# Hidden-layer weight chunks moved through ScalarE's DMA queue with two buffers, and the order of ScalarE's high parts and activations

## The edit

Chunk loads and stores leave SyncE: chunks 0 and 1 are loaded by SyncE at the start into two buffers, and ScalarE issues the other loads (between two GELUs of a tile) and all stores. GpSimd sums into the two buffers in turn. The second buffer and `junk` lie where `w_ring` comes later, so SyncE waits for the checks before it loads `w_ring`. Chunk 0 is stored and checked before the end of stage one. ScalarE's and GpSimd's loops over tiles are unrolled. In stage three, for three of the seven products, the four high parts are made ahead of the four activations in place of by turns.

```diff
+        comb1 = sb("comb1", [P, 8, HALF], F32, before_ring)
+        junk = sb("junk", [P, STORED * HALF], BF16, before_ring)
+        before_ring.close()
         w_ring = sb("w_ring", [P, W_RING, KB // 2, HALF], F32R)
...
-        comb = sb("comb", [P, 8, HALF], F32, one)
+        comb = [sb("comb0", [P, 8, HALF], F32, one), comb1]
...
# SyncE
-            load_chunk(0)
+            for c in range(2):
+                sp.dma_start(comb[c][:, A11:A11 + 3, :], hid_d[c, :, 0:3, :]).then_inc(comb_loaded[c % 2], 16)
+                sp.dma_start(comb[c][:, A21, :], hid_d[c, :, 3, :]).then_inc(comb_loaded[c % 2], 16)
...
-            store_chunk(0, 0, 0)
-            load_chunk(1)
             sp.dma_start(fc2_raw[:, :, :], fc2_w).then_inc(s["fc2_loaded"], 16)
...
                 if more:
                     load_x(t + 1)
-                    store_chunk(layer, k, t + 1)
...
-            with sp.Fori(0, 3) as t:
-                cond2_tile(t, 0, t + 1, True)
-                load_chunk(t + 2)
-            with sp.Fori(3, TILES - 2) as t:
-                cond2_tile(t, 1, t - 3, True)
-                load_chunk(t + 2)
-            cond2_tile(TILES - 2, 1, KB - 1, True)
+            with sp.Fori(0, TILES - 1) as t:
+                cond2_tile(t, True)
...
             sp.wait_ge(s["comb_stored"], 16 * CHUNKS)
+            sp.wait_ge(s["comb_checked"], CHUNKS)
+            sp.wait_ge(s["low_step"], HEAD + W_PIECES)
             for j in range(W_RING):
                 load_w(0, j)
...
# GpSimd
-                pool.wait_ge(s["comb_loaded"], 32 * (c + 1))
+                pool.wait_ge(comb_loaded[c % 2], 32 * (c // 2 + 1))
+                w = comb[c % 2]
...
-            with pool.Fori(0, TILES - 1) as t:
-                cond2_tile(t, True)
-            cond2_tile(TILES - 1, False)
+            for t in range(TILES):
+                cond2_tile(t, t < TILES - 1)
...
# ScalarE
-            def check_chunk(c):
+            def load_chunk(c):
+                act.wait_ge(s["comb_stored"], 16 * (c - 1))
+                act.wait_ge(s["comb_checked"], c - 1)
+                act.dma_start(comb[c % 2][:, A11:A11 + 3, :], hid_d[c, :, 0:3, :]).then_inc(comb_loaded[c % 2], 16)
+                act.dma_start(comb[c % 2][:, A21, :], hid_d[c, :, 3, :]).then_inc(comb_loaded[c % 2], 16)
+
+            def finish_chunk(c):
                 act.wait_ge(s["comb_made"], 4 * (c + 1))
-                if not is_first(c):
+                layer, k = divmod(c, KB)
+                if c:
+                    act.wait_ge(s["comb_stored"], 16 * c)
+                act.dma_start(hid_scratch[layer, :, :, k, :].rearrange("s p c -> p s c"), comb[c % 2][:, 0:STORED, :]).then_inc(s["comb_stored"], 16)
...
+            finish_chunk(0)
             act.wait_ge(s["att_t_out"], B)
             act.sem_inc(s["phase1_over"], 1)
             act.wait_ge(s["phase1_over"], 4)
             act.wait_ge(s["ffn_loaded"], 16 * B)
-            check_chunk(0)

             def cond2_tile(t):
                 for m in range(KH):
+                    if m == 3 and t + 2 < CHUNKS:
+                        load_chunk(t + 2)
...
-            with act.Fori(0, W_PIECES) as t:
+            for t in range(TILES):
                 cond2_tile(t)
-                check_chunk(t + 1)
-                check_piece(t)
-            cond2_tile(TILES - 2)
-            check_chunk(TILES - 1)
-            cond2_tile(TILES - 1)
+                if t < TILES - 1:
+                    finish_chunk(t + 1)
+                if t < W_PIECES:
+                    check_piece(t)
...
                 for m in range(KB):
                     high(pair, o + P3, m)
+                for m in range(KB):
                     act.wait_ge(s["c21_ready"], KB * run + m + 1)
                     gelu("c21", 1, m, x_blk[:, at["c21"], m], "x21_ready")
                 for m in range(KB):
                     high(pair, o + PRODUCTS, m)
+                for m in range(KB):
                     act.wait_ge(s["c22_ready"], KB * run + m + 1)
                     gelu("c22", 1, m, x_blk[:, at["c22"], m], "x22_ready")
                 for m in range(KB):
                     high(pair, o + PRODUCTS + 1, m)
+                for m in range(KB):
                     act.wait_ge(s["c12_ready"], HEAD + KB * run + m + 1)
                     gelu("c12", 0, m, x_blk[:, at["c12"], m], "x12_ready")
```

More of the change, by code:

```diff
@@ L129, in build @@
         xa_hi, xa_lo = yc_hi[:, 0], yc_lo[:, 0]
+        before_ring = ExitStack()
+        comb1 = sb("comb1", [P, 8, HALF], F32, before_ring)
+        junk = sb("junk", [P, STORED * HALF], BF16, before_ring)
+        before_ring.close()
         w_ring = sb("w_ring", [P, W_RING, KB // 2, HALF], F32R)
@@ L145, in build @@
                 unit_mm raw_ready hi_ready act_ready y_ready y_stored
-                comb_loaded comb_made comb_checked comb_stored low_step bits_max bits_summed flag_ready
+                comb_made comb_checked comb_stored low_step bits_max bits_summed flag_ready
                 yc_loaded yc_hi yc_split resid2_loaded sil_ready prod_ready in_mm h_mm w3_part out_mm
@@ L151, in build @@
             s[name] = sem(name)
+        comb_loaded = [sem(f"comb_loaded_{i}") for i in range(2)]
         w_loaded = [sem(f"w_loaded_{i}") for i in range(W_RING)]
@@ L205, in build @@
         x1 = sb("x1", [P, KD, T], F32, one)
-        comb = sb("comb", [P, 8, HALF], F32, one)
+        comb = [sb("comb0", [P, 8, HALF], F32, one), comb1]
         one.close()
         two = ExitStack()
-        junk = sb("junk", [P, STORED * HALF], BF16, two)
         fc2_raw = sb("fc2_raw", [P, KH, SHARED], F32, two)
@@ L325, in _ @@
             load_front(2)
-            def load_chunk(c):
-                if not is_first(c):
[L329 to L338, removed]
-            load_chunk(0)
+            for c in range(2):
+                sp.dma_start(comb[c][:, A11:A11 + 3, :], hid_d[c, :, 0:3, :]).then_inc(comb_loaded[c % 2], 16)
+                sp.dma_start(comb[c][:, A21, :], hid_d[c, :, 3, :]).then_inc(comb_loaded[c % 2], 16)
             store_ffn(0)
@@ L391, in load_x, with cond2_tile @@
                 sp.dma_start(xa[:, :, :], x1_scratch[:, :, bass.ds(t * TW, TW)]).then_inc(s["xa_loaded"], 16)
-            def cond2_tile(t, layer, k, more):
+            def cond2_tile(t, more):
                 if not is_first(t):
@@ L438, in _ @@
             sp.wait_ge(s["comb_stored"], 16 * CHUNKS)
+            sp.wait_ge(s["comb_checked"], CHUNKS)
+            sp.wait_ge(s["low_step"], HEAD + W_PIECES)
             for j in range(W_RING):
                 load_w(0, j)
-            cond2_tile(TILES - 1, None, None, False)
+            cond2_tile(TILES - 1, False)
             load_y(1)
@@ L546, in combine @@
                         pool.wait_ge(s["comb_made"], 4 * c + i)
-                    nc.gpsimd.tensor_tensor(comb[:, out, :], comb[:, in0, :], comb[:, in1, :], op).then_inc(s["comb_made"], 1)
+                    nc.gpsimd.tensor_tensor(w[:, out, :], w[:, in0, :], w[:, in1, :], op).then_inc(s["comb_made"], 1)
             all_iterations(pool, iteration)
@@ L558, in cond2_tile @@
                 pool.wait_ge(s["expert_loaded"], 16 * BT * (t + 1))
-                pool.wait_ge(s["unit_mm"], HEAD + (KH + KD) * t)
+                if t:
+                    pool.wait_ge(s["unit_mm"], HEAD + (KH + KD) * t)
                 settle(pool, "pool_settled")
@@ L656, in low_halves @@
                 return w.bitcast(U16).rearrange("p (n h) -> p n h", h=2)[:, :, 0]
-            def check_chunk(c):
-                act.wait_ge(s["comb_made"], 4 * (c + 1))
-                if not is_first(c):
+            def load_chunk(c):
[4 more added lines that the diff above has]
+            def finish_chunk(c):
+                act.wait_ge(s["comb_made"], 4 * (c + 1))
+                layer, k = divmod(c, KB)
+                if c:
+                    act.wait_ge(s["comb_stored"], 16 * c)
+                act.dma_start(hid_scratch[layer, :, :, k, :].rearrange("s p c -> p s c"), comb[c % 2][:, 0:STORED, :]).then_inc(s["comb_stored"], 16)
+                if c:
                     act.wait_ge(s["comb_checked"], c)
+                if c > 1:
                     act.wait_ge(s["low_step"], HEAD + c - 1)
-                nc.scalar.activation(junk[:, :], low_halves(comb[:, 0:STORED, :].rearrange("p s c -> p (s c)")), ACT.Copy,
-                                     accum_out=low_sums[:, bass.ds(c, 1)]).then_inc(s["comb_checked"], 1)
+                nc.scalar.activation(junk[:, :], low_halves(comb[c % 2][:, 0:STORED, :].rearrange("p s c -> p (s c)")), ACT.Copy,
+                                     accum_out=low_sums[:, c:c + 1]).then_inc(s["comb_checked"], 1)
             def check_piece(t):
                 act.wait_ge(s["comb_checked"], t + 2)
-                nc.scalar.activation(junk[:, 0:PIECE], low_halves(ffn_w[:, bass.ds(t * PIECE, PIECE)]), ACT.Copy,
```

(4 more changed lines are left out.)

## The computation

```python
x = x + attn(cond(x, itok_B_0_8))                     # x: 16 x 256 x 256
def cond2(x, indices):                                 # 256 -> 1024 -> 192 shared + 64 of the expert
    h = gelu(einsum('bnd,hd->bnh', x, fc1_w) + fc1_b)
    shared = einsum('bnh,sh->bns', h, fc2_w) + fc2_b
    expert_x = einsum('bnh,bph->bnp', h, experts_w[indices]) + experts_b[indices][:, None, :]
    return concatenate([shared, expert_x], -1)
def ffn(x):                                            # ternary weights, one scale per output
    h = silu(tlin(x, w1)) * tlin(x, w2)
    h = gelu(tlin(h, h1)); h = gelu(tlin(h, h2))       # 1024 x 1024 each
    return tlin(h, w3)
x = x + ffn(cond2(x, itok_B_0_15))
```

## Where the time went without the edit

| what | value |
|---|---|
| time, median of 3 runs | 1268.65 us (1268.19 to 1270.12) |
| profiled execution: its own time, its span | 1268.22 us, 1266.4 us |
| busy over the span: PE, DVE, ACT, POOL | 91%, 63%, 47%, 17% |
| 396 to 438 us (first tile of stage two): PE busy, granted clock | 27.30 of 42 us, 0.72 |
| 494 to 522 us (one tile): PE busy, DVE busy, clock | 24.69 and 13.64 of 28 us, 0.94 |
| 635 to 793 us (first pair of stage three): PE busy, clock | 151.89 of 158 us, 1.00 |
| matmuls of L1467 with high and with low parts: mean ns of one, idle before them in all | 394 and 390, 13.7 us |
| 112 matmuls of L1467 in the chain of waits, from 725.77 us | 25.74 us, 230 ns each |
| ACT junk<-comb, one | 3192 ns |
| starts of DVE x_blk L1085 in the chain of waits | 698.98, 701.58, 704.19 us |
| expert load starts in the chain of waits, five tiles | 447.81, 475.86, 503.90, 531.88, 560.10 us |
| DMA issue to landing: hid_scratch<-comb (1792 KB), comb<-in_hid_d (768 KB) | 6.2, 4.5 us |

### One profiled run, no edit

One profiled execution on the slowest core, in us unless ns is written; L12 is line 12 of the kernel. 1 busy time (PEld: TensorE's weight loads), 2 busy tenths in 40 slices (PEclk: granted clock), 3 DMA queues, 4 the chain that ended last, 5 costly groups with the idle time before them and its releaser, 6 DMA issues.

```text
span 1266.4 us, 19216 instructions
## 1 busy us (share of the span) xinstructions
PE 1154.4 (91%) x6178; PEld 907.5 (72%) x6178; DVE 803.9 (63%) x1440; ACT 601.0 (47%) x994; POOL 214.6 (17%) x266
## 2 busy tenths in 40 slices
PE   4799999999985798788799999999999999999997
PEld 3577777777754687677688686886868868688785
DVE  2767777777742754454458585685856867567674
ACT  1355565646452343333255455555445554455543
POOL 1243333333322333444100000000000000000000
PEclk9999999999988798988899999999999999999999
DMA  3322222222214344444623352143421434213420
GB/s 97 99 60 79 75 74 77 68 79 70 80 48 150 117 165 150 157 141 141 224 67 130 120 167 101 50 150 116 165 83 50 149 128 154 93 40 132 133 83 34
DMA packets 71163, 135.96 MB, mean 107 GB/s; under 512 B 14272, under 2 KB 32592, under 8 KB 71120
## 3 DMA queue, kind: packets, MB, share of 16 engines
q1 hardware_dynamic: 71120, 135.46, 32.7%
HBM read 107.65 MB, written 30.41 MB: 109 GB/s over the span
## 4 chain that ended last, share of the span: by engine, by line
PE 52%; DVE 16%; issue 9%; DMA 7%; SPq 6%; ACT 5%; POOL 5%; DVEq 0%; POOLq 0%; ACTq 0%
PE bank L1467 17%; PE bank L1429 9%; ACT op_hi L733 5%; DVE op_lo L1032 4%; DMA hid_scratch<-comb 3%; PE bank L1217 3%; POOL comb L547 3%; PE bank L1198 3%; SPq L381 3%; PE bank L1275 2%; PE bank L1479 2%; DVE neg_max L857 2%; PE bank L1238 2%; PE bank L1180 2%; PE bank L1201 2%
## 5 line engine op out<-in xcount | busy, mean ns | idle before, releaser
L1467 PE MATMUL bank<-op_hi,w_ring 128*128 128x512 f32 x896 | 352.8, 394 | 13.7 <-DVE x_blk L1093 7.9
L1467 PE MATMUL bank<-op_lo,w_ring 128*128 128x512 f32 x896 | 349.1, 390 | 0.0
L1032 DVE TENSOR_TENSOR op_lo<-x_blk,op_hi 128x512 fp32r<-128x512 f32 x288 | 194.2, 686 | 120.7 <-ACT op_hi L733 120.7
L1467 PEld LDWEIGHTS bank<-op_hi,w_ring 128*128 128x128 f32 x896 | 168.1, 188 | 62.2 <-DVE x_blk L1089 13.4
L733 ACT ACTIVATE op_hi<-x_blk 128x512 fp32r<-128x512 f32 x288 | 170.7, 621 | 77.0 <-PE bank L1467 62.0
L1467 PEld LDWEIGHTS bank<-op_lo,w_ring 128*128 128x128 f32 x896 | 168.3, 188 | 34.1
L857 DVE TENSOR_REDUCE neg_max<-bank 128x2 f32<-128x512 f32 (+1 forms) x192 | 125.9, 685 | 54.6 <-PE bank L1201 53.6
L599 ACT ACTIVATE p<-bank 128x512 f32<-128x512 f32 x192 | 111.2, 598 | 70.8 <-PE bank L1217 67.3
L757 ACT ACTIVATE x_blk<-x_blk,scales 128x512 f32<-128x512 f32 x96 | 69.5, 724 | 136.5 <-DVE x_blk L1085 49.5
L1429 PE MATMUL bank<-tile_hi,ffn_w 128*128 128x512 f32 x256 | 101.5, 396 | 0.0
L1429 PE MATMUL bank<-tile_lo,ffn_w 128*128 128x512 f32 x256 | 101.5, 396 | 0.0
(11 more groups left out here) (128 smaller groups left out, 1981.3 us busy)
## 6 DMA issues: line engine op xcount, KB each, us to landing
w_ring<-hid_scratch SPq DMA_DIRECT2D x112, 512.0 KB, 4.7
hid_scratch<-comb SPq DMA_DIRECT2D x8, 1792.0 KB, 6.2
comb<-in_hid_d SPq DMA_DIRECT2D x8, 768.0 KB, 4.5
xt<-in_x_t SPq DMA_DIRECT2D x16, 256.0 KB
xtok<-in_x_tok SPq DMA_DIRECT2D x16, 256.0 KB
resid<-in_x_t SPq DMA_DIRECT2D x16, 256.0 KB, 3.1
x_scratch<-x SPq DMA_DIRECT2D x16, 256.0 KB, 2.6
tile_in<-x_scratch SPq DMA_DIRECT2D x8, 512.0 KB, 4.1
```

The lines of the kernel that those rows point to most:

```text
L1032: nc.vector.tensor_tensor(op_lo[:, o % OP_RING, k], x_blk[:, operand_home(o), k], op_hi[:, o % OP_RING, k].bitcast(F32), ALU.subtract).the ...
L1467: last = mm(banks[first_bank + m][:, :], w, read(v[:, q % OP_RING, k, :]), start=k == 0 and v is op_hi and i not in (P2, P3), stop=k == KB ...
```

## Forecast, written ahead of the run

TensorE was taken to set the pace nearly everywhere, with the change acting where it waits. 1268.65 - 21 (six tiles) - 9 (first tile) - 18 (feed-forward stage) + 1 (second chunk's load) = 1222 us, range 1205 to 1241.

## On the chip

Run time went down by 5.1%.

The changed kernel takes 1204.62 us (median of 4 runs, 1201.95 to 1206.03) against 1269.2 us before (4 runs): a ratio of 0.9489, 95% interval 0.9469 to 0.9509. The profiled execution has a span of 1200.2 us and is the fastest of the four.

A forecast was written before the change was run, and what follows sets the result against it.

The forecast's parts named there:

- -21 (six tiles of stage two): Middle stage: expert loads go out about 6 us earlier; 3.5 us kept for each of six tiles, 21 us.
- -9 (its first tile): First tile of the middle stage: fc2 weights no longer land behind a store and a chunk load, 9 us.
- -18 (stage three): Feed-forward stage: high parts ahead cut the 2.6 us link, against 1.84 us of matmuls; 18 us gained.
- +1 (stage one): Start of the kernel: loading a second chunk there may cost 1 us.
- the mechanism in stage three: Feed-forward stage: product, VectorE's sum, GELU, high part, low part repeat every 2.6 us; high parts ahead cut this link.
- most of the 23.5 us of waits go: Feed-forward stage: of TensorE's listed waits for VectorE, 23.5 us, 18 us go once the link is cut.
- the last tile, forecast to keep its wait: Last tile of the middle stage: no gain, since SyncE still waits for the last store there.
- the 3.7 us a tile of waiting should go: Middle stage: with stores and chunk loads off SyncE, TensorE's 3.7 us wait per tile for expert weights disappears.
- what I had counted on the other side only: Middle stage: GpSimd's earlier work runs into VectorE's activation splits, a low part taking 1.63 instead of 0.69 us.
- The fear that GpSimd would come to lie over the splits: Middle stage: GpSimd over six of eight splits, fc2 delayed 7 us a tile, about 1284 us; slower 0.03.

## Review

### Why the prediction was wrong

The forecast was 1222 us with a range from 1205 to 1241, as a sum of -21 (six tiles of stage two), -9 (its first tile), -18 (stage three) and +1 (stage one). The measured time is 1204.6 us, just under the range. The direction was right, and so was the mechanism in stage three; but that term was sized at 18 us and measured 40.7 us, and the 22.7 us between them are more than the whole miss of 17 us. That stage two as a whole came out at 30.2 us less in the profiled execution (241.9 to 211.7 us) against 30 forecast is luck: one of its terms was too large by 4.6 us and the other too small by 4.3 us.

**The main cause is ScalarE's order in stage three, worth 40.7 us of the 64.6.** With that order alone the kernel took 1228.2 us against 1268.9 us, and stage three took 590.9 us in place of 631.6. (With the chunk transfers moved and the old order kept, stage three took 631.7 us.) Before, ScalarE made a high part and a GELU by turns, and so each block's GELU, the next high part, VectorE's low part and its sum formed one chain of 2.6 us a step, against 1.8 us of matmuls. With the high parts ahead the chain is cut, and TensorE runs through stage three without a gap, 146.5 us a pair.

**The step that failed: that "most of the 23.5 us of waits go", put at 18 us.** The prediction took the gain of stage three from the idle times that the profile lists before matmuls, 35 waits of TensorE in the kernel before. The mechanism was the one predicted, but the list showed 23.5 us where 40.7 us were lost.
- Each listed wait starts at the modelled end of the matmul before it. That matmul is drawn 390 ns long, though the next could have started after 227 ns, and the first one after the wait is drawn longer too (500 ns). With the chunk transfers moved and the old order kept, a step of eight matmuls took 2.61 us where 1.81 are needed, 0.79 us lost, with 0.47 to 0.49 us listed: 0.3 us more for each of 35 waits, some 10.5 us. The first pair of tiles in the kernel before bears it out: nine waits, 6.1 us listed, plus 9 x 0.3 = 2.7, are 8.8 us; the pair took 155.7 us (634.99 to 790.67) against 146.5, 9.2 us more.
- The other three pairs lost more, 31.5 us together or 10.5 each, and in them the granted clock fell behind the waits of the last layer: 0.76 on average in the seven us from 935, from 1092 and from 1249 us of the kernel before, so partly at 1.2 in place of 2.4 GHz, 1.7 us of full clock each time. The first pair has the same waits and kept 1.00. By the difference between the pairs the estimate is about 4 us for the three (1.3 each over the first pair's 9.2).
- Together 23.5 + 10.5 + 4 are 38 us of 40.7; the rest wasn't resolved, and 0.3 us a wait is not a constant: with the old order for two of the three products, 15 listed waits of 8.1 us in all went with 15.8 us lost. And I had held back 5.5 us of the 23.5 for waits that would stay; none stayed.

The weight loads would have told it ahead of time. In a stretch of the kernel before's second pair they were busy for 119.86 of 156.33 us (length, then PE, PEld):

```profile
790.67:947.00 156.33, 150.26 (x638) 119.86 (x638) 106.06 (x166) 80.52 (x132) 0.00 (x0) 0.99 0.34 115
```

That is 77%; a load of 188 ns for every matmul at the unhindered 230 ns is 82%, and the pair without waits has 82% too (120.25 of 146.5 us). The Trainium skill, in "Perfetto Trace Analysis", section "Tensor Engine Instruction (MATMUL, LD_WEIGHTS)", says that the end of a matmul in the profile is estimated and not observed, and in section "Identifying the Most-Contended Engine" that the busy share of matmuls is no good measure of how near TensorE is to its limit, and that the share of peak FLOPs and the busy share of the weight loads are to be used instead. The trace agrees, with the 77% and 82% above.

**Is it one product of the three or all?** The times fit a lag that builds up. With by-turns order for the last of three products alone, the kernel took 1206.9 us, the same as the full change; with it for the first two, 1220.7 us, 16 us more; with it for all three, 1247.3 us. So the lag of four steps in the last product (3 us) is absorbed by what follows, and that of eight or twelve is not. Whether the first or the second product alone would also cost nothing was not tried.

**The six middle tiles: 21 us forecast, 16.4 us measured** (165.6 to 149.1 us from the first tile's expert half of fc2 to the seventh's; the last tile, forecast to keep its wait, took 31.9 and 31.7 us). That the store held up the expert loads was right, and it left the chain. But the step "the 3.7 us a tile of waiting should go" held only by half: in these six tiles TensorE's listed waits for the expert weights fell from 22.3 to 10.7 us, and in the whole of stage two 24.4 us are left. The chain from the last product of a tile through SyncE's register loads and issues (8.5 us), the expert transfer (3.28 us) and GpSimd's splits (4.9 us) closes on itself, in the tile shown at 24 us. And a cost was left out: with the chunk loads on ScalarE's queue the expert loads meet them. The six that the chain goes through took 2.6 to 5.4 us, 22.6 us in all, where those before took 2.6 us each: 7 us more. On the other side the clock gained: the mean granted clock of five of these tiles was 0.97 in place of 0.93. Moreover, the profiled execution is the fastest of its four. In the four other kernels with the moved transfers stage two took 214.8 to 215.2 us in place of 211.7, so its gain over the 241.9 us of before is nearer to 27 us than to 30 in a typical execution. How the gain of stage two divides among the moved stores, the moved loads, the second buffer and the unrolled loops was not tried.

**The first tile: 9 us forecast, 13.3 us measured.** The weights landed after 7.4 us of stage two in place of 17.4 (404.96 - 397.6 and 410.34 - 392.9), 10 us sooner. To that comes what I had counted on the other side only: VectorE's eight activation splits were done before GpSimd began, so each low part took 0.69 us, where before four of the eight took 0.98 to 1.64 us beside GpSimd's work. The Trainium skill, in "SBUF — State Buffer", section "Who interferes with whom", says that VectorE and GpSimd share a port pair and that one is blocked while the other's instruction holds it; the trace agrees, 1.63 against 0.69 us. Against these gains stands a new wait of 4.7 us for the expert weights, whose second load took 6.87 us beside a chunk load, and 2.54 us before. The fear that GpSimd would come to lie over the splits was mostly unfounded: in the tile that starts at 453 us seven of eight low parts took 0.69 us, the last 0.98.

**Stage one: +1 us forecast, +4.7 us measured.** The second chunk's load at the start was seen as a cost, but the transfer behind it in the same queue took 7.72 us in place of 5.28, and two issues of 0.43 us stood before it, so the transfer of the first maxima moved 3.5 us later. All of the extra arises in the first 84 us: the first attention output was copied 5.0 us later (83.78 against 78.79 us), the last one 4.8 us later. With that load moved to late in stage one the first output came 1.9 us sooner, but stage two started at 396.9 us, only 0.7 us sooner. The remaining 3 us before that first output are open; two executions of the same stage one, of the kernel before and of that with the order changed alone, are already 0.8 us apart there.

### What to carry to other kernels

When an engine takes turns between work that others wait for and work that itself waits for others, compare the period of that loop with the period of the bottleneck, and sum the difference over the steps until something absorbs it: undoing the order for the last of three products cost nothing here, for the first two 16 us, for all three 41 us. Size a TensorE wait by the spacing of matmul starts against that of an unhindered run (2.61 against 1.81 us), or by the weight loads' share, not by the idle time before a matmul. And when a transfer leaves a loop, add up what is left of the loop (here 24 us) before the gain is put down as the whole wait, and look at what the moved transfer will run beside on the other queue.

### What the runs showed of the hardware

- The granted clock in stage three fell behind two waits of TensorE in the last layer, listed at 1.1 and 1.4 us (0.66 from 917 to 922 us in the kernel with the moved transfers alone, most of it at 1.2 of 2.4 GHz, after 5 us with 2.86 us busy), in three of four pairs; in the first pair the same two waits left it at 1.00. Without these waits it was 1.00 on average from 609 to 1197 us.
- The second expert load of a tile (256 KB) took 2.6 us in tiles two to seven of the kernel before. With a chunk load of 768 and 256 KB in flight from another engine's queue it took up to 5.37 us in the middle tiles and 6.87 us in the first; when it was issued 4.8 us after the chunk load (508.09 and 512.91 us), it took 2.60 us.
- The first transfer of the ffn weights to DRAM (192 KB) took 5.28, 5.63, 6.33, and 7.72 to 8.12 us in the chains of the kernels. All of 7.72 us and more have the second chunk's load ahead of them; the 6.33 us came without it.
